# Three-layer macaron block: half passes around a layer change replaced by full passes, a stair of tiles and woven transposes

## The edit

There are 24 passes, all of 8 tiles (384 slabs). In the last pass of layers 0 and 1, slabs 10 to 15 are done as a stair: tile 0 takes all six, the others two; then tile 1 takes its last four, the others two; then the rest. Tiles so finish one after another, VectorE adds, normalises (columns 2048 to 4095; ScalarE has the rest) and copies out a quarter of the rows, and the transposes of the next layer's tiles 0 and 1 stand in the stair. The transposes of tiles 2 to 7 are woven, a quarter at a time, with head matmuls (slabs 0 to 7) of tiles at least two behind; at the end of that, tiles 6 and 7 do their eight heads. The start has the same weave. Tiles' deviations and scales are computed one tile at a time at each layer; at the start ScalarE takes the next tile's square root ahead of the last copy of a tile. The first slab loads are issued in three groups (2, 3, 3) instead of two (4, 4). The mask reductions begin one pass earlier.

```diff
-PASSES = ([(0, og, ALL) for og in range(7)] + [(0, 7, A), (0, 7, B)]
-          + [(1, 0, A), (1, 0, B)] + [(1, og, ALL) for og in range(1, 7)] + [(1, 7, A), (1, 7, B)]
-          + [(2, 0, A), (2, 0, B)] + [(2, og, ALL) for og in range(1, 8)])
-NP = len(PASSES)
+NP = 24
 NS = 16 * NP
-READY = (0, 2, 4, 6, 7, 8, 8, 8)
+AVAIL = ((0, 1, 2, 3, 5, 6, 7, 8), (0, 0, 4, 5, 6, 7, 8, 8))
+STAIR = 10
+TR_AT = {18: (0, 0), 22: (0, 1), 26: (0, 2), 30: (0, 3),
+         34: (1, 0), 37: (1, 1), 40: (1, 2), 44: (1, 3)}
...
+    def row_buf(layer, t, k):
+        return rows[(4 * t + k) % 3] if layer == 0 else (xnb[0], xnb[1], U[1], xnb3)[k]
+    def tr_bank(layer, t, k):
+        if t == 0:
+            return 0 if layer else 6 + k % 2
+        return t - 1 + k % 2
...   (ScalarE)
+        deviation(0, 0)
         for t in range(8):
-            ln, n = t // 4, 4 * (t % 4)
-            deviation(ln, (t,))
-            apply(ln, n)
-            apply(ln, n + 1)
-            copy_out(ln, n)
-            apply(ln, n + 3)
-            for k in range(1, 4):
-                copy_out(ln, n + k)
+            apply(0, t, 0)
+            apply(0, t, 1)
+            copy_out(0, t, 0)
+            apply(0, t, 3)
+            copy_out(0, t, 1)
+            copy_out(0, t, 2)
+            if t < 7:
+                deviation(0, t + 1)
+            copy_out(0, t, 3)
...
-        for ln in range(2, 6):
-            deviation(ln, A if ln % 2 == 0 else B)
-            normalise(ln)
+        for layer in (1, 2):
+            deviation(layer, 0)
+            for t in range(8):
+                apply(layer, t, 0)
+                apply(layer, t, 1)
+                copy_out(layer, t, 0)
+                copy_out(layer, t, 1)
+                if 2 <= t < 7:
+                    deviation(layer, t + 1)
+                copy_out(layer, t, 2)
+                if t < 2:
+                    deviation(layer, t + 1)
...   (TensorE)
+        def stair(layer):
+            n = 0
+            for u in range(3):
+                for t in range(u, 8):
+                    for j in range(STAIR + 2 * u, 16 if t == u else STAIR + 2 * u + 2):
+                        if n in TR_AT:
+                            transposes(layer + 1, *TR_AT[n])
+                        s = 128 * layer + 112 + j
+                        if t == u:
+                            slab_ready(t_, s)
+                        ins = pair(s, t)
+                        n += 1
+                        if t == 7 and j < 15:
+                            ins.then_inc(tSlab, 1)
+        def head(layer, j, t, first, fresh):
+            if first:
+                copied(t_, layer, t, 3)
+                copied(t_, layer, min(t + 1, 7), 2)
+            if fresh:
+                slab_ready(t_, 128 * layer + j)
+            return pair(128 * layer + j, t)
+        for layer in range(3):
+            avail = AVAIL[min(layer, 1)]
+            for t in range(2 if layer else 0, 8):
+                new = [(j, t - 2) for j in range(avail[t] if t >= 2 else 0)]
+                new += [(j, u) for j in range(avail[t - 1], avail[t]) for u in range(t - 2)]
+                for k in range(4):
+                    transposes(layer, t, k)
+                    for j, u in new[len(new) * k // 4:len(new) * (k + 1) // 4]:
+                        head(layer, j, u, j == 0, u == t - 2)
+            for j in range(RING):
+                for t in (6, 7):
+                    ins = head(layer, j, t, j == 0, t == 6)
                 ins.then_inc(tSlab, 1)
+            for s in range(128 * layer + RING, 128 * layer + 112 + (STAIR if layer < 2 else TAIL)):
+                slab(s)
+            if layer < 2:
+                stair(layer)
         for t in range(8):
-            ln, n = t // 4, 4 * (t % 4)
-            transposes(ln, n)
-            transposes(ln, n + 1)
-            if t == 7:
-                for s in range(2):
-                    head(s, 6)
-            transposes(ln, n + 2)
-            if t == 7:
-                for s in range(2, RING):
-                    head(s, 6)
-            transposes(ln, n + 3)
-            if t:
-                for s in range(READY[t - 1], READY[t]):
-                    for u in range(t):
-                        head(s, u)
-            if t != 6:
-                for s in range(READY[t]):
-                    head(s, t)
-        for j in range(RING, 16):
-            slab(0, j)
-        for p in range(1, NP):
-            for j in range(16 if p < NP - 1 else 12):
-                slab(p, j)
-                if p in LN_IN:
-                    for n in range(16):
-                        if min(15, n + 3) == j:
-                            transposes(LN_IN[p], n)
+            tail(NP - 1, t)
...   (VectorE, at a layer change)
+        def change(layer):
+            p = 8 * layer - 1
+            add(p, 0)
+            pass_stats(p, 0)
+            aggregate(layer, 0)
+            for t in range(8):
+                if t:
+                    copy_out(layer, t - 1, 3)
+                scales(layer, t)
+                apply(layer, t, 2)
+                apply(layer, t, 3)
+                if t == 0:
+                    prep(128 * layer)
+                    prep(128 * layer + 1)
+                if t < 7:
+                    add(p, t + 1)
+                    pass_stats(p, t + 1)
+                    aggregate(layer, t + 1)
+                for j in ((), (2, 3), (4,), (5,), (6,), (7,), (), ())[t]:
+                    prep(128 * layer + j)
+            copy_out(layer, 7, 3)
...   (GpSimd)
-        for s in range(4):
+        for s in range(2):
             load(s)
         g.wait_ge(sX[1][3], 16)
-        for s in range(4, RING):
+        for s in range(2, 5):
             load(s)
+        g.wait_ge(sX[3][3], 16)
+        for s in range(5, RING):
+            load(s)
```

More of the change, by code:

```diff
@@ L160, in slab_ready, with applied, transposed, copied @@
         eng.wait_ge(vPrep, s + 1)
[L162 to L180, removed]
-        else:
[L182 to L190, removed]
-        else:
[L192 to L196, removed]
+    def row_buf(layer, t, k):
[4 more added lines that the diff above has]
+        return t - 1 + k % 2
+    def applied(eng, layer, t, k):
+        if layer == 0:
+            if k == 2:
+                eng.wait_ge(vApp, t + 1)
+            else:
+                eng.wait_ge(aApp, 3 * t + min(k, 2) + 1)
+        elif k >= 2:
+            eng.wait_ge(vApp, 8 + 16 * (layer - 1) + 2 * t + k - 1)
+        else:
+            eng.wait_ge(aApp, 24 + 16 * (layer - 1) + 2 * t + k + 1)
+    def transposed(eng, layer, t, k):
+        eng.wait_ge(tTr, 32 * layer + 4 * t + k + 1)
+    def copied(eng, layer, t, k):
+        if layer == 0:
+            eng.wait_ge(aXT, 4 * t + k + 1)
+        elif k == 3:
+            eng.wait_ge(vXT, 8 * (layer - 1) + t + 1)
+        else:
+            eng.wait_ge(aXT, 32 + 24 * (layer - 1) + 3 * t + k + 1)
+    def copy_src_dst(layer, t, k):
+        b = tr_bank(layer, t, k)
         return xnT[:, D * t + 1024 * k:D * t + 1024 * (k + 1)], psT[:, 1024 * b:1024 * (b + 1)]
@@ L206, in sync_prog @@
                             ).then_inc(sX[t][c], 16)
-        for p, (layer, og, tiles) in enumerate(PASSES):
+        for p in range(NP):
+            layer, og = p // 8, p % 8
             if p:
-                s.wait_ge(gBias, pass_end(p - 1))
+                s.wait_ge(gBias, 8 * p)
+            if layer and og == 0:
+                transposed(s, layer, 7, 3)
             s.dma_start(out=bias[:], in_=bass.AP(ab if layer == 1 else fb, 512 * og,
                                                  [[0, 128], [1, 512]])).then_inc(sBias, 16)
-            if p == FIRST[0, 7]:
+            if p == 7:
                 s.wait_ge(vBm, 1)
@@ L216, in sync_prog @@
                 s.wait_ge(sBmS, 16)
-            if p in (FIRST[0, 7], FIRST[1, 0]):
-                h = 0 if layer == 0 else 1
-                slab_ready(s, 16 * LAST[0, 6 + h] + 15)
+            if p in (7, 8):
+                h = p - 7
+                slab_ready(s, 16 * (6 + h) + 15)
                 for j in range(4):
@@ L230, in store_y @@
     def store_y(eng, p, odd, done):
-        _, og, tiles = PASSES[p]
-        for t in tiles:
+        og = p % 8
+        for t in range(8):
             if t % 2 == odd:
-                eng.wait_ge(vEv, EV[p, t] + 1)
+                eng.wait_ge(vEv, 8 * p + t + 1)
                 eng.dma_start(out=y[128 * t:128 * (t + 1), 512 * og:512 * (og + 1)],
@@ L242, in act_prog, with deviation @@
         a.activation(junk[:], epsc[:], AF.Sqrt)
[L244 to L260, removed]
+        def deviation(layer, t):
+            a.wait_ge(vAgg, 8 * layer + t + 1)
+            a.activation(std[:, t:t + 1], mv[:, 2 * t + 1:2 * t + 2], AF.Sqrt, bias=epsc[:]
+                         ).then_inc(aStd, 1)
@@ L261, in apply @@
+        def apply(layer, t, k):
+            a.wait_ge(vNmi, 8 * layer + t + 1)
+            if layer == 0 and 4 * t + k >= 3:
```

(198 more changed lines are left out.)

80 lines of the change are left out of this document (16 added, 64 removed).

## The computation

```python
x = x + 0.5 * ffn(layernorm(x), qweight, scales, scaled_zeros, bias)
x = x + attn(layernorm(x), mask, weight, bias)
x = x + 0.5 * ffn(layernorm(x), qweight, scales, scaled_zeros, bias)
# x: [4, 2048, 4096] float32
# ffn:  w = qweight * scales + scaled_zeros (groups of 128 inputs); x @ w.T + bias, w is 4096 x 4096
# attn: w = weight, 32 x 32 blocks set to 0 where the mask has no 1;  x @ w.T + bias
```

## Baseline

| | |
|---|---|
| time, median of 3 (lowest to highest) | 1493.19 us (1492.98 to 1493.4) |
| the profiled execution: its time; span of its slowest core | 1491.31 us; 1489.7 us |
| TensorE (PE) / VectorE / ScalarE / GpSimd busy | 94% / 67% / 11% / 35% |
| 0 to 100 us (the start): TensorE busy | 54.1 us of 100 |
| 100 to 400 us (full passes): TensorE busy | 293.3 us of 300 |
| 480 to 620 us (layer change 1): TensorE busy | 125.0 us of 140 |
| 980 to 1100 us (layer change 2): TensorE busy | 104.3 us of 120 |

### Its profile

How to read it: one execution, slowest core, us unless ns; L and a number is a source line. 1 busy time by engine, 2 the same in 40 slices (tenths; PEclk the granted TensorE clock), 3 DMA queues, 4 the chain that set the end, 5 groups by cost and what they waited for, 6 DMA issues and landing times.

```text
span 1489.7 us, 20171 instructions; the slowest of 8 cores (1478.8 to 1489.7 us)
## 1 busy us (share of the span) xinstructions
PE 1398.2 (94%) x6775; PEld 655.6 (44%) x6912; DVE 998.5 (67%) x1274; ACT 170.5 (11%) x166; POOL 528.8 (35%) x678
## 2 busy tenths in 40 slices
PE   2769999999999899999999999988899999999999
PEld 1434444444444355444444444444444444444444
DVE  6838687888888976545546545657886666666765
ACT  4740000000000165000000000036500000000000
POOL 1023433433434333343243243433334424424422
PEclk9889999999999899999999999999999999999999
DMA  9722344544544377755555555783452443443442
GB/s 276 247 71 85 92 129 140 164 139 142 166 141 127 118 119 108 123 83 78 85 83 74 85 85 78 104 133 110 142 156 83 140 145 96 131 148 103 117 141 78
DMA packets 95428, 181.33 MB, mean 122 GB/s; under 512 B 10720, under 2 KB 11872, under 8 KB 95328
## 3 DMA queue, kind: packets, MB, share of 16 engines
q0 software_dynamic: 66816, 121.66, 37.8%
q1 hardware_dynamic: 14688, 33.20, 7.2%
q10 hardware_dynamic: 13824, 25.17, 5.3%
HBM read 171.47 MB, written 16.91 MB: 126 GB/s over the span
## 4 chain that ended last, share of the span: by engine, by line
PE 84%; DVE 5%; issue 5%; DMA 3%; ACT 2%; SPq 0%; DVEq 0%; ACTq 0%; POOLq 0%
PE ps L384 82%; DVE ring L478 3%; PE psT L375 3%; DMA R<-x_in 2%; ACT xnb L263 1%; DMA ring<-wl 1%; DVE R L492 1%; ACT xnT L269 1%; DVE stats L498 1%; DVE ring L481 1%; SPq L204 0%; DVE R L490 0%; DVE mv L513 0%; DMA ring<-ql 0%; DVE xnT L539 0%
## 5 line engine op out<-in xcount | busy, mean ns | idle before, releaser
L384 PE MATMUL ps<-ring,xnT 128*128 128x512 bf16 x6007 | 1350.1, 383 | 20.1 <-DVE ring L481 8.0
L384 PEld LDWEIGHTS ps<-ring,xnT 128*128 128x128 bf16 x6144 | 603.3, 99 | 740.8 <-issue 44.0
L320 POOL DMA_DIRECT2D ring<-ql x288 | 158.4, 551 | 611.4 <-PE ps L384 579.8
L481 DVE TENSOR_TENSOR ring<-ring,U 128x1024 bf16<-128x1024 bf16 x288 | 301.1, 1045 | 30.3 <-DVE ring L478 0.5
L478 DVE TENSOR_TENSOR ring<-ring,U 128x1024 bf16<-128x1024 bf16 x288 | 236.1, 820 | 112.7 <-DMA ring<-ql 112.4
L472 DVE TENSOR_TENSOR ring<-ring,U 128x1024 bf16<-128x1024 bf16 x160 | 170.3, 1073 | 160.5 <-DMA ring<-wl 160.4
L333 POOL TENSOR_TENSOR R<-R,bias 128x512 f32<-128x512 f32 x192 | 248.5, 1295 | 8.0 <-POOL bias L328 4.3
L320 POOL DMA_DIRECT2D ring<-wl x160 | 87.5, 547 | 307.7 <-PE ps L384 303.6
L492 DVE SCALAR_TENSOR_TENSOR R<-ps,R 128x512 f32<-128x512 f32 x128 | 79.1, 682 | 84.1 <-PE ps L384 84.1
L498 DVE BATCH_NORM_STATS2 stats<-R 128x6 f32<-128x512 f32 x192 | 127.4, 684 | 11.4 <-DMA R<-x_in 11.3
L375 PE MATMUL psT<-idn_sb,xnb 128*128 128x128 bf16 x688 | 58.4, 236 | 60.4 <-ACT xnb L263 49.1
(11 more groups left out here) (14 smaller groups left out, 32.3 us busy)
## 6 DMA issues: line engine op xcount, KB each, us to landing
ring<-ql POOLq DMA_DIRECT2D x288, 256.0 KB, 2.7
ring<-wl POOLq DMA_DIRECT2D x160, 256.0 KB, 4.2
R<-x_in SPq DMA_DIRECT2D x32, 512.0 KB, 21.0
mb<-mask ACTq DMA_DIRECT2D x64, 256.0 KB, 2.9
y<-R SPq DMA_DIRECT2D x32, 256.0 KB, 2.6
y<-R ACTq DMA_DIRECT2D x32, 256.0 KB, 2.8
bias<-fb SPq DMA_DIRECT2D x18, 256.0 KB, 4.3
U<-szl POOLq DMA_DIRECT2D x16, 256.0 KB, 4.1
```

The lines of the kernel that those rows point to most:

```text
L320: g.dma_start(out=ring[s % RING][:], in_=src[16 * og + s % 16]).then_inc(sW[s % RING], 16)
L384: ins = t_.matmul(ps[:, 512 * t:512 * (t + 1)], xnT[:, D * t + 128 * kt:D * t + 128 * (kt + 1)], ring[s % RING][:, 512 * kk:512 * (kk + 1) ...
L481: v.tensor_tensor(w3, w3, bass.AP(U[og % 2], 512, [[1024, 128], [0, 2], [1, 512]]), ALU.add).then_inc(vPrep, 1)
```

## Measured

Change in run time: -1.6%.

| | before | after |
|---|---|---|
| time, median | 1493.09 us | 1469.28 us |
| ratio, 95% interval | | 0.9836 [0.9816, 0.9855] |
| profiled execution: time; span of the slowest core | 1491.31; 1489.7 us | 1466.22; 1464.6 us |
| instructions of the second slab operation on VectorE (x) | 288 | 256 |

About 24 us faster, 10 more than the forecast and inside its range.

A forecast was written before the change was run, and what follows sets the result against it. TensorE sets the time through the middle of a pass; the change acts at the start and the two layer changes. 10 + 2 x 2 = 14 us less gives 1480 us, range 1466 to 1497 us.

The forecast's parts named there:

- 10 from the start: Start: four tiles save about 8 us and the wait for slab 8 mostly goes, minus 10 us.
- 2 from each change: Two layer changes: each loses about 20 us of TensorE before, about 17 us idle afterwards; gain 2 us each.
- four tiles whose turn ScalarE sets at 8.1 us: Start: ScalarE's normalisations, copies and root set 8.1 us per tile instead of about 10.5; four tiles save about 8 us.
- the wait for slab 8: End of the start: this wait of 2.96 us mostly goes.
- the loop: Start: each tile's round from aggregate to next aggregate, about 10.5 us; weaving matmuls between transposes leaves ScalarE's 8.1 us.
- the second loading and preparation of 64 slabs: Layer changes: the 64 slabs that half passes load and prepare a second time go, but off the path.
- a chain of 8 us per tile: Layer changes, tiles 2 to 7: normalisations, transposes, copies, head matmuls and next scales take about 8 us per tile, an estimate.
- TensorE idle for about 17 us: Layer changes: TensorE has 3.6 to 7.1 us of work against about 8 us per tile, so about 17 us idle.
- The strongest way to the other side: Layer changes: thin work between transposes leaves TensorE at half clock, each loses 30 us, not 20; 1503 us; slower 0.20.

## Afterwards

### Why the prediction was right, and where its steps were not

The main cause of the 24 us is the start, 13.2 us shorter (137.5 to 124.3 us up to the end of the first 512 columns); the layer changes give 3.4 and 6.2 us, the full passes nothing. The forecast was 14 us: 10 from the start and 2 from each change.

- **The start: right cause, mis-sized terms.** Of the forecast 10 us, 8 were to come from four tiles whose turn ScalarE sets at 8.1 us instead of 10.5, and some 2 from the wait for slab 8. The sum was loose: the rows it used give turns of 11.7 and 10.4 us, and four times 2.4 us is 9.6. The new turn is 8.0 to 8.2 us, as said, and the wait for slab 8 went from 2.9 us to nothing. But only two turns got shorter, and tile 7's statistics came 5.0 us earlier (81.8 to 76.8). Up to tile 5 the statistics follow the input in both kernels: the last quarter of tile 5 lands at 55.6 us before and 57.2 after, its statistics are there at 60.4 and 60.7. More came behind the statistics: from tile 7's to the first matmul of slab 8 23.8 us became 18.1, as the square root follows by 0.5 us instead of 3.9 and tile 7's four groups of transposes start within 5.2 us instead of 8.6. Another 2.5 us were saved after slab 8. That a term too large met gains not foreseen is luck.
- **What the two parts of it do.** The forecast let the weave shorten the loop. With the start's matmuls in blocks again the start took 9.0 us more, though tile 7's statistics came at 77.4 us: the weave's worth is that tile 7's transposes don't stand behind a block (80.96 instead of 86.61 us in the slowest cores) and fewer matmuls are left after them. The square root put back behind the last copy cost 6.9 us of the start, 2.9 by later statistics of tile 7 and most of the rest by that tile's own root. The weave works without the earlier root (a start of 131.2 us, 6.3 below the old one); the earlier root without the weave, in the old kernel, gave 0.6 us.
- **The layer changes: the step that failed.** The forecast put the second loading and preparation of 64 slabs off the path. The preparation was on it. With one of VectorE's two operations left out in the quantised half passes, the old kernel's changes fell from 203.5 to 193.5 and from 202.1 to 196.8 us. So the old changes were held up by VectorE at the half passes. Full passes leave out as many operations; that the changed kernel gains by this is inferred, and the second loading wasn't tested by itself.
- **What the new changes pay.** The forecast was a chain of 8 us per tile and TensorE idle for about 17 us of each change. Transposes of tiles 3 to 7 begin 7.2 to 8.5 us apart, and the idle time is 15.2 us in change 1 and 12.5 in change 2 (15.6 and 15.8 before). Some 3 us of each change's gain are TensorE's busy time, with half as long or less at half clock (6.8 and 3.4 us instead of 13.7 and 10.2). Not forecast was a wait of 4.3 us for the ninth weight slab (slab 8) of the second layer in change 1. It comes from the block mask's second half, loaded at the same moment: with that load held back until slab 8 was prepared the waits for slabs were 0.7 us, change 1 took 193.6 instead of 200.1 us, the kernel 1459.05 us. This is why change 1 gained less than change 2.
- **The weave in the changes is worth nothing that the runs show.** With matmuls in blocks there, change 2 took 195.9 us as with the weave, and change 1 194.9, close to the 193.6 of the weave without the mask in its way.
- **The strongest way to the other side** was half clock from thin work, 10 us more lost in each change. The time at half clock fell instead. What it costs depends on what sets the time. In the old kernel's start, matmuls that belong to nothing, put into TensorE's waits, took it from 23.9 to 13.7 us, and the start was no shorter (138.6 us, 137.5 without them): there it was a sign of waits that other engines set. In the changed kernel's change 1 one tile's turn took 8.0 to 8.3 us in the six cores with 3.4 us at half clock and 6.6 in the two without, at the same idle time: there it did cost, 1.4 to 1.7 us.

Not tested apart are the stair, the first loads in three groups and the earlier mask reductions.

### What to carry to other kernels

Before work off the bounding engine is called free, look at the stages where that work is doubled: an engine busy 67% over the span was busy 95% in the stretch that mattered. Of a change in several parts, run each part undone and each part alone: one part here gave 0.6 us alone and 6.9 us beside the other. When a stage is packed tighter, list what else is let go by the same event; a small load that nobody needs yet can hold up the one that the next step waits for.

### What the runs showed of the hardware

In the old kernel, matmuls put into TensorE's waits raised the granted clock from 0.83 to 1.00 between 80 and 110 us and bought no time. The Trainium skill (TensorE: Matmul & The Clock Gate, section "HAM oscillation — how this bites in real kernels") prices throttled time at half of it; an estimate by that page for the 10.2 us of half clock that the filled waits took out of the start would be 5.1 us, and the run shows none (138.6 us against 137.5), so there the measurement decides against it. In the changed kernel's change 1 the trace agrees with it: 3.4 us at half clock made one tile's turn 1.4 to 1.7 us longer.

Four loads of 64 KB on one queue, let go within two microseconds ahead of one slab's load on another, made it 8.1 instead of 4.8 us from request to preparation, though the DMA engines had been nearly idle for 40 us; a load of the bias went ahead of it in both runs. The Trainium skill (DMA: Bandwidth & Descriptors, section "Queues, rings and completion order") says that a DMA engine takes turns between the queues that have work; the trace agrees so far as a load on one queue was slowed by loads on another.
